# Reading the dense rows in four pieces per role, and VectorE work in another order, in a fused attention and expert kernel

## The chip, the cores and the metric

One core of one Trainium2 chip. The metric is the time of one execution on the device, in microseconds. All work of the 32 sequences is done in one launch.

## What is computed

The input x is 32 x 256 x 128 in float32. The kernel adds causal attention with 16 heads of size 8 and a position bias, and then the best two of eight experts:

```python
h = layernorm(x)
Q, K, V = (h @ W.T split into 16 heads of 8 for W in (W_Q, W_K, W_V))
attn = Q @ K.T / sqrt(8) + slope[head] * min(k - q, 0), masked to k <= q
x = x + concat(softmax(attn) @ V) @ W_O.T
h = layernorm(x); xn = h * rsqrt(mean(h * h) + eps) * ln_w
vals, idx = top_k(xn @ Wg + bg, 2); w = softmax(vals)
x = x + sum over the two experts e of w_e * (silu(xn @ W1a[e] + b1a[e]) * (xn @ W1b[e] + b1b[e]) @ W2[e] + b2[e])
```

## The kernel before

**Two parts.** Part A works through the 32 sequences (called images here, after the name of a buffer): attention, the second layer norm, the router, and the scattering of each token's row to the regions of its two experts in DRAM. Part B runs the experts over tiles of 512 rows and mixes the results. The change touches part A alone.

**Scores on the tensor engine.** A score matmul multiplies a dense operand, 128 partitions of which 96 hold roles of queries or keys (high and low halves of the float32 values, so that three products give float32 precision), by a masked operand, in which each head group's rows are in place and the rest is zero. Both are brought into place by a round trip through DRAM. ScalarE and VectorE make `hi` and `lo` of an image's queries and keys from the projection (L814, L815), SyncE writes them to the DRAM tensor `roles` (`write_roles`, L375, L376, L379), waits for `image_written`, and reads them back: `read_masked` with four DMAs (L359), one per head group, of 24 partitions with two runs of 2 KB each, and `read_dense` with one DMA (L350) of 96 partitions with 4 KB each. There are two such reads per image: `km` and `qd` (masked keys, dense queries) for a first pass that finds the row maxima, and later `qm` and `kd` (masked queries, dense keys) for the pass with the exponential.

**The schedule.** `schedule` runs an `iteration(i, h)` on every engine for i from -3 to 35 and h = 0, 1 (each h is half of the heads). In iteration i TensorE makes the scores of image i + 1 for the maxima (`for_max(0)` to `for_max(2)`), the scores of image i for the exponential (`for_exp`), weighs the values of the half before, transposes the maxima (L946), and, at h = 0 behind `for_max(1)`, projects image i + 2 (`project`). `for_max(0)` at h = 0 waits for `s1_placed`, which counts the landings of km and qd. The pieces for the router are at h = 1 of even i (`transpose_rows`, L874, and `router`) and of odd i (`count_rows`). Three pairs of PSUM banks are shared by the two passes. A bank is free again when VectorE has reduced it (`max_ready`) or ScalarE has taken its exponential (`exp_ready`).

**The order on the queues around the change.** The order is written out by hand, one stream for each engine. SyncE issues at h = 0: the qm and kd read of image i + 1, the maxima rows of image i (L402, `qm<-maxT`), and the roles of image i + 2. At h = 1 it issues the km and qd read of image i + 2 and again the maxima rows. VectorE does in each half: a first router step, `maxima(g, 0)`, a second router step, `weighted_values` (L598, L600: the attention output divided by its denominators, for which it waits on `oq_ps`, the transposes that end the half before), a third router step, statistics (L625 to L551), `maxima(g, 1)`, at h = 1 of even i `scaled_rows` (L642, L645, L647: four normalised row tiles for the router, with result numbers and a second copy), and `maxima(g, 2)`. TensorE's L946 waits for `on_ready`, since it writes the PSUM bank that `weighted_values` reads. `scaled_rows` waits for `scale_ready` and, since it overwrites `xrows`, for `scattered`: the 8 indirect DMAs of GpSimd (L459) with the rows of the group before have landed.

The dense read before:

```python
sp.dma_start(buf[0:ROLES, par, :, :].rearrange("r c s -> r (c s)").bitcast(fp32),
             image[par, first_block:first_block + 3, :, :].rearrange("b (r g) x -> g (b r) x", g=NG)
             ).then_inc(placed, 16)
```

Of the kernel before, what the change touches and what calls it, by code (L numbers as in the profile page):

```python
# [15 lines left out]
def build_program(nc, x_in, wq_in, wk_in, wv_in, wo_in, const_f32, const_bf16, const_dense, const_masked, ln_w_in, wg_in, bg_in, w1a_in, b1_in,  # L16
                  w1b_in, w2_in, b2_in, route_f32, route_bf16, empty_in, result_rows_in, out):
    fp32 = mybir.dt.float32
# [34 lines left out]
    with ctx:  # L53
# [45 lines left out]
        with ExitStack() as part_a:  # L99
            def sba(name, shape, dt):  # L100
                return part_a.enter_context(nc.sbuf_tensor(name, shape, dt))
# [17 lines left out]
            lo = sba("lo", [P, 2, S], fp32r)  # L119
            qd = sba("qd", [P, 2, NC, S], fp32r)  # L120
            kd = sba("kd", [P, 2, NC, S], fp32r)
            qm = sba("qm", [P, 2, 2, NG, 2, S], fp32r)
# [144 lines left out]
            def within(n):  # L267

                return not isinstance(n, int) or 0 <= n < NB

            def placed_by(n, par):

                return 40 * n + (40 if par else 80)

# [27 lines left out]
            def _(sp):  # L302
# [14 lines left out]
                for m in range(2):  # L317
                    for w, buf in enumerate((qd, kd)):
                        sp.dma_start(buf[ROLES:P, m, :, :].rearrange("r c s -> r (c s)").bitcast(fp32),
                                     dense_dram[:, w * NC * S:(w + 1) * NC * S]).then_inc(rows_set, 16)  # L320
                sp.wait_ge(masked_zero, 2)
# [32 lines left out]
                def read_masked(buf, first_block, par, placed):  # L354

                    rows = image[par, first_block:first_block + 3, :, :].rearrange("b (r g) (p x) -> g (b r) p x", g=NG, p=2)
                    for g in range(NG):
                        first = g * ROLES // NG
                        sp.dma_start(buf[first:first + ROLES // NG, par, :, g, :, :].rearrange("r p c s -> r p (c s)").bitcast(fp32),  # L359
                                     rows[g]).then_inc(placed, 16)  # L360

# [19 lines left out]
                def iteration(i, h, even):  # L381
                    par = 0 if even else 1

                    if h == 0 and within(i + 1):
                        sp.wait_ge(image_written, 48 * (i + 2))
                        sp.sem_inc(turn_s, 1)
                        wait(sp, s2_ps, 12 * i)
                        sp.sem_inc(turn_s, 1)
                        read_masked(qm, 0, 1 - par, s2_placed[1 - par])
                        read_dense(kd, 3, 1 - par, s2_placed[1 - par])  # L390
                    if h == 1 and within(i + 2):
                        sp.wait_ge(image_written, 48 * (i + 3))
                        sp.sem_inc(turn_s, 1)
                        wait(sp, s1_ps, 12 * i + 12)
                        sp.sem_inc(turn_s, 1)
                        read_masked(km, 3, par, s1_placed[par])
                        read_dense(qd, 0, par, s1_placed[par])
# [143 lines left out]
            def _(dve):  # L541
# [90 lines left out]
                def scaled_rows(i):  # L632
# [82 lines left out]
                def iteration(i, h, even):  # L715
# [7 lines left out]

                    pick(0)
                    if within(i + 1):
                        maxima(g, 0)
                    pick(1)
                    if h == 0 and within(i - 2):
                        weighted_values(i - 1, 1)
                    if h == 1 and within(i - 1):  # L730
                        weighted_values(i, 0)
                    pick(2)
                    if h == 1:
                        if within(i - 2):
                            save_statistics(i, even)
                        if not isinstance(i, int) or i + 4 < NB:
# [69 lines left out]
            def _(pe):  # L806
                pe.wait_ge(w_loaded, 96)
                pe.wait_ge(wq_scaled, 1)
                pe.wait_ge(wb_scaled, 1)
                pe.wait_ge(rows_set, 16 * 8)  # L810

# [31 lines left out]

                def scores(bank_of, dense, masked, par, p, u, done):

                    for b in range(2):
                        block = slice(0, P) if (u == 0) == (dense is qd) else slice(P, S)
# [4 lines left out]
                        nc.tensor.matmul(bank_of(u, b), dense[:, par, 2 * p + (b if u == 0 else u - 1), block], moving,  # L852
                                         start=False, stop=True, skip_group_check=True).then_inc(done, 1)
# [49 lines left out]
                def iteration(i, h, even):  # L903
# [4 lines left out]
                    def for_max(u):  # L908
                        if within(i + 1):
                            masks_for_max(i, h, u)  # L910
                            if u == 0 and h == 0:
                                pe.wait_ge(s1_placed[1 - par], placed_by(i + 1, 1 - par))
                            scores(bank1, qd, km, 1 - par, h, u, s1_ps)

                    def for_exp(u):
                        if within(i):
                            masks_for_exp(i, h, u)
                            if u == 0:
                                if h == 0:
                                    pe.wait_ge(s2_placed[par], placed_by(i, par))  # L920
                                pe.wait_ge(max_placed[h], 16 * (i + 1))
                            scores(bank2, kd, qm, par, h, u, s2_ps)

# [396 lines left out]
def layout_constants():  # L1320
# [17 lines left out]
    for c in range(NC):  # L1338
        for g in range(NG):
            slope = float(slopes[NG * c + g])  # L1340
            for k in range(S):
# [4 lines left out]
                k_rows[4 + 2 * g, c, k], k_rows[5 + 2 * g, c, k] = high, value - high  # L1346
    dense = np.concatenate([q_rows.reshape(32, -1), k_rows.reshape(32, -1)], 1).astype(np.float32)
    masked = np.concatenate([km_rows.reshape(2, -1), qm_rows.reshape(2 * NG, -1)], 0).astype(np.float32)
# [42 lines left out]
```

## Time and profile before

| what | value |
|---|---|
| runs shown, lowest, median, highest | 1166.96, 1171.35, 1172.6 us |
| time of the profiled execution | 1182.27 us |
| its span in the profile | 1180.4 us |
| mean granted TensorE clock | 0.923 of full speed |
| TensorE busy | 962.4 us (82% of the span) |
| VectorE busy | 732.5 us (62%) |
| ScalarE busy | 506.6 us (43%) |
| GpSimd busy | 359.7 us (30%) |
| part A | about 24 to 708 us of the span |
| part B, its main loop | about 763 to 1138 us |

The span is cut in 40 slices on the page, so one digit stands for 29.5 us. In the rows further down, PE is TensorE, PEld its weight loads, DVE VectorE, ACT ScalarE, POOL GpSimd, SP SyncE; `<-` behind idle time names what ended it. A granted clock of 1.0 is 2.4 GHz, 0.5 is 1.2 GHz.

### The profile page before, as it was taken

The numbers are of one execution on the slowest core, as the hardware profiler recorded it, in microseconds if no ns is written. First come the engines' busy times: TensorE is split into PE (matmuls) and PEld (weight loads), VectorE is DVE, ScalarE is ACT, GpSimd is POOL, SyncE is SP. The second block draws the span as 40 slices with busy tenths as digits, with TensorE's granted clock in tenths as the row PEclk, the third lists the DMA queues.
The fourth block names the chain that finished last, engine by engine and source line by source line (L and its number), as shares of the span: only waits on it lengthen the run. The fifth ranks groups of instructions, "written<-read, shape, count | busy, mean of one in ns | idle before, by whom it ended". The sixth has DMA issues, their size and how long they took to land. (4 is left out here: it accounts for less than half of the span.)

```text
span 1180.4 us, 25451 instructions
## 1 busy us (share of the span) xinstructions
PE 962.4 (82%) x7236; PEld 727.3 (62%) x7237; DVE 732.5 (62%) x2005; ACT 506.6 (43%) x958; POOL 359.7 (30%) x467
## 2 busy tenths in 40 slices
PE   1388898988898989889889883299999999999940
PEld 0255565655665656556656552288888888888830
DVE  3355586866777677668757564265665656566638
ACT  0044454544454444445435450244444444444425
POOL 3000113421442243134213235224444333334430
PEclk9688999999999999989989895599999999999975
DMA  5544434434443443334354340621111112111139
GB/s 133 159 141 137 138 129 129 146 113 142 136 135 123 137 137 134 114 127 139 119 186 136 118 165 31 209 56 55 55 56 56 55 55 62 56 54 54 37 106 347
DMA packets 96995, 136.28 MB, mean 115 GB/s; under 512 B 12453, under 2 KB 67109, under 8 KB 96613
## 3 DMA queue, kind: packets, MB, share of 16 engines
q1 hardware_dynamic: 87864, 116.87, 31.4%
q0 software_dynamic: 9088, 18.89, 4.7%
q8 instruction: 21, 0.34, 0.1%
q14 instruction: 22, 0.17, 0.0%
HBM read 86.43 MB, written 52.72 MB: 118 GB/s over the span
## 5 line engine op out<-in xcount | busy, mean ns | idle before, releaser
L580 DVE TENSOR_REDUCE negmax<-sc 128x2 f32<-128x512 f32 (+1 forms) x384 | 246.8, 685 | 149.6 <-PE sc L852 144.7
L496 ACT ACTIVATE pk<-sc 128x512 f32<-128x512 f32 x384 | 209.0, 600 | 73.3 <-PE sc L852 70.0
L1290 PE MATMUL ab_ps<-xhl,w_now 128*128 128x512 f32 x936 | 235.4, 401 | 3.2 <-DVE w_now L1249 2.7
L1153 POOL DMA_INDIRECT expert_outputs<-ys,result_now x156 | 149.3, 957 | 245.8 <-DVE ys L1255 208.2
L852 PE MATMUL sc<-km,qd 128*128 128x512 f32 x384 | 147.8, 467 | 69.8 <-DMA qd<-roles 69.8
L1290 PEld LDWEIGHTS ab_ps<-xhl,w_now 128*128 128x128 f32 x936 | 170.8, 189 | 36.9 <-DVE w_now L1249 4.0
L1181 ACT ACTIVATE sa<-ab_ps,bias_now 128x512 f32<-128x512 f32 x156 | 107.5, 689 | 191.2 <-PE ab_ps L1290 188.3
L1226 DVE SCALAR_TENSOR_TENSOR hT<-ab_ps,bias_now,sa 128x512 f32<-128x512 f32 x156 | 117.0, 750 | 99.9 <-ACT sa L1181 79.9
L1311 PEld LDWEIGHTS y_psb<-w,hT 128*128 128x128 f32 x1248 | 145.3, 192 | 4.7 <-issue 1.4
L852 PE MATMUL sc<-qm,kd 128*128 128x512 f32 x384 | 146.6, 463 | 0.0
L1311 PE MATMUL y_psb<-w,hT 128*128 x1248 | 145.7, 275 | 1.0 <-DVE hT L1226 1.0
L423 POOL TENSOR_SCALAR var_eps<-mean_var 128x2 f32<-128x2 f32 x32 | 6.1, 190 | 417.7 <-DVE mean_var L551 417.7
L502 ACT COPY oT<-x 128x512 f32<-128x512 f32 x64 | 37.5, 586 | 208.2 <-PE x L865 208.2
L459 POOL DMA_INDIRECT expert_inputs<-xrows,slot_now x112 | 109.2, 975 | 41.5 <-issue 41.5
L852 PEld LDWEIGHTS sc<-km,qd 128*128 128x128 f32 x384 | 63.6, 198 | 87.4 <-DMA qd<-roles 80.1
L823 PE MATMUL sc<-cb 128*128 128x256 bf16 x512 | 99.1, 275 | 0.0
L862 PE MATMUL x<-pk,va 128*32 128x256 f32 x1024 | 90.4, 429 | 0.0
L820 PE MATMUL sc<-cb 128*128 128x512 bf16 x256 | 80.8, 399 | 0.0
L852 PEld LDWEIGHTS sc<-qm,kd 128*128 128x128 f32 x384 | 65.2, 197 | 12.5 <-issue 2.2
L823 PEld LDWEIGHTS sc<-cb 128*128 128x128 bf16 x512 | 45.1, 99 | 19.7 <-issue 15.4
L865 PE MATMUL x<-pk,va 128*32 128x128 f32 x1024 | 56.4, 295 | 0.0
L1255 DVE TENSOR_TENSOR ys<-y_psb,b 128x512 f32<-128x512 f32 x39 | 27.0, 692 | 44.4 <-PE y_psb L1311 44.4
(131 smaller groups left out, 1171.7 us busy)
## 6 DMA issues: line engine op xcount, KB each, us to landing
roles<-hi SPq DMA_DIRECT2D x64, 256.0 KB
km<-roles SPq DMA_DIRECT2D x128, 96.0 KB
qd<-roles SPq DMA_DIRECT2D x32, 384.0 KB
qm<-roles SPq DMA_DIRECT2D x128, 96.0 KB
kd<-roles SPq DMA_DIRECT2D x32, 384.0 KB
xg<-expert_inputs SPq DMA_DIRECT2D x39, 264.0 KB, 2.9
roles<-lo SPq DMA_DIRECT2D x32, 256.0 KB
yg<-expert_outputs SPq DMA_DIRECT2D x32, 256.0 KB, 4.2
```

Of the source, the lines that this page charges most:

```text
L459: nc.gpsimd.indirect_dma_start(xs_dram, bass.IndirectOffsetOnAxis(slots[:, choice, t:t + 1], 0), rows[:, t, choice, :], None).then_inc(sca ...
L496: nc.scalar.activation(out.rearrange("p g q -> p (g q)"), bank2(u, b), ACT.Exp).then_inc(exp_ready, 1)
L580: reduce(dst, src, AX.X, ALU.max, negate=True).then_inc(max_ready, 1)
L820: nc.tensor.matmul(bank, ident_bf, pattern, start=True, stop=False, skip_group_check=True)
L823: nc.tensor.matmul(diag, ident_bf, pattern[:, 0:2 * P], start=True, stop=False, skip_group_check=True)
L852: nc.tensor.matmul(bank_of(u, b), dense[:, par, 2 * p + (b if u == 0 else u - 1), block], moving, start=False, stop=True, skip_group_check ...
L862: nc.tensor.matmul(X[1][32 * head:32 * head + 32, c * S:(c + 1) * S], va[:, par, 0, first_head + head, :], pk0[:, p, c, head, :], start=Tr ...
L1153: nc.gpsimd.indirect_dma_start(ys_dram, bass.IndirectOffsetOnAxis(result_now[:, 1 - s, t:t + 1], 0), ys[:, 1 - s, t, :], None).then_inc(y_ ...
L1181: nc.scalar.activation(sa[:, c % 2, :], ab_ps[c % 2][0][:, :], ACT.Silu, bias=bias_now[:, s, c:c + 1]).then_inc(silu_ready, 1)
L1226: stt(hT[:, s, c, :], ab_ps[c % 2][1][:, :], bias_now[:, s, FC + c:FC + c + 1], sa[:, c % 2, :], ALU.add, ALU.mult).then_inc(h_ready, 1)
L1290: last_i = nc.tensor.matmul(ab_ps[c % 2][ab][:, :], w1_now[:, s, wpart, ab, c * P:(c + 1) * P], xhl[:, s, xpart, :], start=m == 0, stop=m ...
L1311: last_i = nc.tensor.matmul(y_psb[o][:, t * D:(t + 1) * D], hT[:, o, c, t * P:(t + 1) * P], w2[:, bass.ds(e[0] * F + c * D, D)], start=c = ...
```

## The change

Three edits.

1. `qd` and `kd` become one tile `dense`, in which for a partition, a buffer and a half of the heads the two channels of queries stand beside the two of keys. `read_dense` is now four DMAs (one for each head group), each of 24 partitions with two runs of 2 KB, the form of the masked reads. The semaphores count 8 DMAs a read and no longer 5 (`placed_by`). The constant rows of both are set with two DMAs of 32 rows of 8 KB in place of four of 4 KB.
2. On VectorE `weighted_values` stands ahead of the first router step and of `maxima(g, 0)` in every half.
3. `scaled_rows` is cut in two. Its four scaling instructions and its waits for `scale_ready` and `scattered` stand behind the statistics, ahead of `maxima(g, 1)`. The two copies (`rows_twice`) stay where they were.

```diff
-            qd = sba("qd", [P, 2, NC, S], fp32r)
-            kd = sba("kd", [P, 2, NC, S], fp32r)
+            dense = sba("dense", [P, 2, 2, 2, 2, S], fp32r)
...
-                return 40 * n + (40 if par else 80)
+                return 64 * n + (64 if par else 128)
...
-                def read_dense(buf, first_block, par, placed):
-
-                    sp.dma_start(buf[0:ROLES, par, :, :].rearrange("r c s -> r (c s)").bitcast(fp32),
-                                 image[par, first_block:first_block + 3, :, :].rearrange("b (r g) x -> g (b r) x", g=NG)
-                                 ).then_inc(placed, 16)
+                def rows_of(w, par):
+
+                    return image[par, 3 * w:3 * w + 3, :, :].rearrange("b (r g) (p x) -> g (b r) p x", g=NG, p=2)
+
+                def read_dense(w, par, placed):
+
+                    for g in range(NG):
+                        first = g * ROLES // NG
+                        sp.dma_start(dense[first:first + ROLES // NG, par, :, w, :, :].rearrange("r p c s -> r p (c s)").bitcast(fp32),
+                                     rows_of(w, par)[g]).then_inc(placed, 16)
...
                     last.then_inc(xf_ready, 2)
+
+                def rows_twice(i):
+
+                    rows, _ = rows_and_slots(i)
                     nc.vector.tensor_copy(rows[:, :, :, D].bitcast(u32), result_row[:, bass.ds(2 * i - 8, RT), :])
...
-                    pick(0)
-                    if within(i + 1):
-                        maxima(g, 0)
-                    pick(1)
                     if h == 0 and within(i - 2):
                         weighted_values(i - 1, 1)
                     if h == 1 and within(i - 1):
                         weighted_values(i, 0)
-                    pick(2)
+                    pick(0)
+                    if within(i + 1):
+                        maxima(g, 0)
+                    pick(1, 2)
...
+                    if h == 1 and picks_at(i, even):
+                        scaled_rows(i)
                     if h == 0 and within(i + 3):
                         normalise(i + 3)
                     pick(3)
...
                     if h == 1 and picks_at(i, even):
-                        scaled_rows(i)
+                        rows_twice(i)
```

SyncE, the last km and qd read of the program and what stands around it (`roles<-lo` is the end of an image's write, `qm<-maxT` the maxima rows). Before:

```order
L379 DMA roles<-lo 128x2x256
L359 DMA km<-roles 24x2x512 x4
L350 DMA qd<-roles 96x1x1024
L402 DMA qm<-maxT 2x8x256
L359 DMA qm<-roles 24x2x512 x4
```

Now:

```order
L382 DMA roles<-lo 128x2x256
L362 DMA km<-roles 24x2x512 x4
L355 DMA dense<-roles 24x2x512 x4
L405 DMA qm<-maxT 2x8x256
L362 DMA qm<-roles 24x2x512 x4
```

The single `qd` read has become four `dense` reads, and the maxima rows are queued behind all eight.

VectorE, h = 1 of an even i in the steady loop: the second layer norm's statistics (`mv`) end the half before, then the new half begins. Before:

```order
L614 BN_STATS stats<-xs 128x6
L620 BN_AGGR mv<-stats 128x2 x2
...
L580 TENSOR_REDUCE negmax<-sc 128x4
...
L598 RECIPROCAL rden<-x 128x16
L600 TENSOR_TENSOR on<-x,rden 128x128
```

Now:

```order
L617 BN_STATS stats<-xs 128x6
L623 BN_AGGR mv<-stats 128x2 x2
...
L601 RECIPROCAL rden<-x 128x16
L603 TENSOR_TENSOR on<-x,rden 128x128
...
L583 TENSOR_REDUCE negmax<-sc 128x4
```

The reciprocal and the division (`rden`, `on`) have moved ahead of the two reductions of `maxima(g, 0)`.

VectorE, the same half somewhat later, from the statistics of the next image (`mean_var`) to `maxima(g, 2)`; the four scalings of `xrows` and the two reductions of `maxima(g, 1)` are shown once each. Before:

```order
L551 BN_AGGR mean_var<-stats 128x2 x2
...
L580 TENSOR_REDUCE negmax<-sc 128x2
...
L642 TENSOR_SCALAR xrows<-xs,mv_all,scale 128x128
...
L645 COPY xrows<-result_row 128x8
L647 COPY xrows<-xrows 128x4x128
...
L580 TENSOR_REDUCE negmax<-sc 128x2
```

Now:

```order
L554 BN_AGGR mean_var<-stats 128x2 x2
...
L645 TENSOR_SCALAR xrows<-xs,mv_all,scale 128x128
...
L583 TENSOR_REDUCE negmax<-sc 128x2
...
L652 COPY xrows<-result_row 128x8
L654 COPY xrows<-xrows 128x4x128
...
L583 TENSOR_REDUCE negmax<-sc 128x2
```

The four scalings stand ahead of the pair of reductions, the two copies behind it.

## Rows read from the trace of the kernel before

**Rows 1.** the profile's page, its first line

```profile
span 1180.4 us, 25451 instructions
```

**Rows 2.** stretches: busy us (instructions) by engine, clock, DMA share, GB/s

```profile
23.50:105.90 82.40, 49.43 (x317) 30.79 (x318) 34.97 (x85) 22.07 (x46) 4.21 (x9) 0.79 0.45 142
105.90:588.80 482.90, 427.93 (x3648) 289.04 (x3647) 344.11 (x1103) 235.05 (x492) 137.53 (x214) 0.96 0.41 132
588.80:658.50 69.70, 58.46 (x459) 39.78 (x458) 42.49 (x135) 29.66 (x63) 18.32 (x25) 0.88 0.46 151
```

**Rows 3.** TensorE's waits, 23.5 to 105.9 us (total us, times, longest)

```profile
PE sc L852 <- DMA qd<-roles: 31.3, 4, 12.4
```

**Rows 4.** TensorE's waits, 105.9 to 588.8 us

```profile
PE sc L852 <- DMA qd<-roles: 33.4, 13, 3.7
PE x L946 <- DVE on L600: 12.3, 10, 1.2
PE x L874 <- DVE xrows L642: 3.8, 11, 0.4
```

**Rows 5.** TensorE's waits, 588.8 to 658.5 us

```profile
PE x L874 <- DVE xrows L642: 5.9, 2, 5.5
PE sc L852 <- DMA qd<-roles: 4.3, 2, 2.7
```

**Rows 6.** stretches from one image's projection to the next, columns of rows 2

```profile
286.70:305.00 18.30, 16.78 (x156) 11.37 (x155) 14.55 (x49) 9.73 (x22) 5.92 (x11) 1.00 0.37 116
305.00:326.90 21.90, 19.41 (x154) 13.02 (x153) 14.51 (x47) 10.27 (x23) 6.65 (x8) 0.92 0.45 146
...
345.10:365.80 20.70, 17.81 (x154) 12.26 (x153) 14.56 (x47) 9.91 (x22) 6.65 (x8) 1.00 0.46 152
```

**Rows 7.** order of time, an even iteration: start, length, instruction, [idle before]

```profile
307.01 0.40 SPq L375 DMA_DIRECT2D roles<-hi  x1
...
312.41 1.56 SPq L359 DMA_DIRECT2D km<-roles  x4
...
314.02 0.66 SPq L350 DMA_DIRECT2D qd<-roles  x1
...
321.35 0.73 PE L852 MATMUL sc<-km,qd 128*128 128x512 f32 x2 [2.02 <-DMA qd<-roles]
```

**Rows 8.** the DMA engines behind those reads, columns of rows 2

```profile
314.00:316.00 2.00, 1.65 (x12) 1.10 (x10) 2.00 (x8) 1.35 (x3) 0.66 (x1) 1.00 0.64 176
316.00:317.00 1.00, 1.00 (x9) 0.98 (x10) 1.00 (x3) 0.28 (x1) 0.00 (x0) 1.00 0.24 82
...
317.60:319.00 1.40, 1.40 (x14) 1.23 (x13) 0.72 (x4) 0.97 (x2) 0.00 (x0) 1.00 0.39 123
```

**Rows 9.** order of time, second half of an odd iteration

```profile
293.92 1.29 DVE L580 TENSOR_REDUCE negmax<-sc 128x4 f32<-128x512 f32 x2
...
295.13 0.25 DVE L598 RECIPROCAL rden<-x 128x16 f32<-128x16 f32 x1
295.41 0.29 DVE L600 TENSOR_TENSOR on<-x,rden 128x128 f32<-128x128 f32 x1
...
295.85 0.38 PE L946 MATMUL x<-cf,parts 128*16 128x128 f32 x2 [1.23 <-DVE on L600]
```

**Rows 10.** order of time, VectorE and GpSimd in the even iteration

```profile
311.36 0.96 POOL L459 DMA_INDIRECT expert_inputs<-xrows,slot_now  x1 [0.30 <-issue]
...
313.21 0.25 DVE L551 BATCH_NORM_AGGREGATE mean_var<-stats 128x2 f32<-128x6 f32 x2 [0.15 <-DVE stats L547]
313.59 1.29 DVE L580 TENSOR_REDUCE negmax<-sc 128x2 f32<-128x512 f32 x2
...
314.80 1.11 DVE L642 TENSOR_SCALAR xrows<-xs,mv_all,scale 128x128 f32 x4
...
315.96 0.66 PE L874 MATMUL x<-cf,xrows 128*128 128x128 f32 x4 [0.35 <-DVE xrows L642]
```

**Rows 11.** VectorE's waits, 105.9 to 588.8 us

```profile
DVE negmax L580 <- PE sc L852: 87.0, 54, 4.9
```

More of the change, by code:

```diff
@@ L119, in build_program @@
             lo = sba("lo", [P, 2, S], fp32r)
-            qd = sba("qd", [P, 2, NC, S], fp32r)
-            kd = sba("kd", [P, 2, NC, S], fp32r)
+            dense = sba("dense", [P, 2, 2, 2, 2, S], fp32r)
+            QUERIES, KEYS = 0, 1
             qm = sba("qm", [P, 2, 2, NG, 2, S], fp32r)
@@ L317, in _ @@
                 for m in range(2):
-                    for w, buf in enumerate((qd, kd)):
-                        sp.dma_start(buf[ROLES:P, m, :, :].rearrange("r c s -> r (c s)").bitcast(fp32),
-                                     dense_dram[:, w * NC * S:(w + 1) * NC * S]).then_inc(rows_set, 16)
+                    sp.dma_start(dense[ROLES:P, m, :, :, :, :].rearrange("r p w c s -> r (p w c s)").bitcast(fp32),
+                                 dense_dram).then_inc(rows_set, 16)
                 sp.wait_ge(masked_zero, 2)
@@ L346, in load_more, with read_masked @@
                         sp.dma_start(xs_dram[E * REGION * CHUNK:, :], empty_in[E * CHUNK:, :]).then_inc(empty_filled, 16)
-                def read_dense(buf, first_block, par, placed):
-                    sp.dma_start(buf[0:ROLES, par, :, :].rearrange("r c s -> r (c s)").bitcast(fp32),
-                                 image[par, first_block:first_block + 3, :, :].rearrange("b (r g) x -> g (b r) x", g=NG)
-                                 ).then_inc(placed, 16)
-                def read_masked(buf, first_block, par, placed):
-                    rows = image[par, first_block:first_block + 3, :, :].rearrange("b (r g) (p x) -> g (b r) p x", g=NG, p=2)
+                def rows_of(w, par):
[5 more added lines that the diff above has]
+                                     rows_of(w, par)[g]).then_inc(placed, 16)
+                def read_masked(buf, w, par, placed):
                     for g in range(NG):
@@ L359, in read_masked @@
                         sp.dma_start(buf[first:first + ROLES // NG, par, :, g, :, :].rearrange("r p c s -> r p (c s)").bitcast(fp32),
-                                     rows[g]).then_inc(placed, 16)
+                                     rows_of(w, par)[g]).then_inc(placed, 16)
                 def write_roles(n, par):
@@ L388, in iteration @@
                         sp.sem_inc(turn_s, 1)
-                        read_masked(qm, 0, 1 - par, s2_placed[1 - par])
-                        read_dense(kd, 3, 1 - par, s2_placed[1 - par])
+                        read_masked(qm, QUERIES, 1 - par, s2_placed[1 - par])
+                        read_dense(KEYS, 1 - par, s2_placed[1 - par])
                     if h == 1 and within(i + 2):
@@ L395, in iteration @@
                         sp.sem_inc(turn_s, 1)
-                        read_masked(km, 3, par, s1_placed[par])
-                        read_dense(qd, 0, par, s1_placed[par])
+                        read_masked(km, KEYS, par, s1_placed[par])
+                        read_dense(QUERIES, par, s1_placed[par])
                     n, p = i + h, 1 - h
@@ L809, in _ @@
                 pe.wait_ge(wb_scaled, 1)
-                pe.wait_ge(rows_set, 16 * 8)
+                pe.wait_ge(rows_set, 16 * 6)
                 def project(par):
@@ L842, in masks_for_exp, with scores @@
                         mask(bank2(u, b), causalT, u, 0)
-                def scores(bank_of, dense, masked, par, p, u, done):
+                def scores(bank_of, w, masked, par, p, u, done):
                     for b in range(2):
-                        block = slice(0, P) if (u == 0) == (dense is qd) else slice(P, S)
+                        block = slice(0, P) if (u == 0) == (w == QUERIES) else slice(P, S)
                         if u == 0:
@@ L851, in scores @@
                             moving = masked[:, par, p, 2 * b:2 * b + 2, u - 1, :]
-                        nc.tensor.matmul(bank_of(u, b), dense[:, par, 2 * p + (b if u == 0 else u - 1), block], moving,
+                        nc.tensor.matmul(bank_of(u, b), dense[:, par, p, w, b if u == 0 else u - 1, block], moving,
                                          start=False, stop=True, skip_group_check=True).then_inc(done, 1)
@@ L912, in for_max @@
                                 pe.wait_ge(s1_placed[1 - par], placed_by(i + 1, 1 - par))
-                            scores(bank1, qd, km, 1 - par, h, u, s1_ps)
+                            scores(bank1, QUERIES, km, 1 - par, h, u, s1_ps)
                     def for_exp(u):
@@ L921, in for_exp @@
                                 pe.wait_ge(max_placed[h], 16 * (i + 1))
-                            scores(bank2, kd, qm, par, h, u, s2_ps)
+                            scores(bank2, KEYS, qm, par, h, u, s2_ps)
                     for_max(0)
@@ L1346, in layout_constants @@
                 k_rows[4 + 2 * g, c, k], k_rows[5 + 2 * g, c, k] = high, value - high
-    dense = np.concatenate([q_rows.reshape(32, -1), k_rows.reshape(32, -1)], 1).astype(np.float32)
+    dense = np.stack([m.reshape(32, 2, 2 * S) for m in (q_rows, k_rows)], 2).reshape(32, -1).astype(np.float32)
     masked = np.concatenate([km_rows.reshape(2, -1), qm_rows.reshape(2 * NG, -1)], 0).astype(np.float32)
```

## The prediction

> **What bounds the kernel now.** I read the page's head first and then the busy times by stretch. The profiled execution took 1182.27 us with a span of 1180.4 [rows 1]. The edits touch part A alone, so three stretches matter: the first four images (82.4 us), the 24 of the steady schedule (482.9 us, 20.1 each) and the last three projections (69.7 us) [rows 2]. In the steady stretch TensorE is busy for 427.9 of 482.9 us, VectorE for 344.1, ScalarE for 235.1. TensorE's granted clock is 0.96 there. A busy engine at a lowered clock is not all work, so I take the cost of the clock off: 482.9 x 0.04 is 19 us by the rounded row. In one even iteration the clock is 0.92 over 21.9 us, 1.75 us lost, and in the odd ones it is 1.00 [rows 6]. I take 17 us for the stretch, which leaves 427.9 - 17 = 411 us of work at full clock, 17.1 us an image.
>
> The waits of TensorE say where the other 55 us are: 33.4 us for the landing of the km and qd read, 12.3 us at L946 for VectorE's division, 3.8 us at L874 for the scaled rows [rows 4]. The same landing costs 31.3 us in the first stretch [rows 3] and 4.3 in the third [rows 5]. TensorE is the bound, and what keeps it from running through is above all one DMA.
>
> The order of time shows why that read is late [rows 7]. The four masked reads are issued from 312.41 to 313.97, the dense read from 314.02 to 314.68, and TensorE goes on at 321.35, after 2.02 us of waiting: 8.9 us after the first issue. The windows over the DMA engines tell the two kinds of read apart [rows 8]. From 314 to 316 us, while masked packets run, 64% of the 16 engines are busy at 176 GB/s. From 316 to 317 it is 24% at 82 GB/s: about 4 of 16 engines. The dense read is 384 KB (393,216 bytes), and at 82 GB/s it needs 4.8 us. That is the tail for which TensorE waits.
>
> **The dense read in four pieces.** Each piece has the form of a masked read (24 partitions, two runs of 2 KB), 96 KB each, and the same total. Its price is in the rows of that read: SyncE issues four in 1.56 us [rows 7], and by 316.0, 3.6 us after the first issue, the DMA load has fallen to that of the dense read alone [rows 8]. At the 176 GB/s of the masked window 393,216 bytes take 2.2 us. So the eight reads end near 316.0 + 2.2 = 318.2, 5.8 us after the first issue and 3.1 us sooner than now. TensorE asked at 321.35 - 2.02 = 319.33, so the wait goes, with 1.1 us to spare. If the four ran only at 123 GB/s, the rate of the window in which masked and dense packets mix [rows 8], they would take 3.2 us and end at 319.2, still in time. The other end is no gain at all, 321.35.
>
> The Trainium skill bears on whether the spread happens ("DMA: Bandwidth & Descriptors", Queues, rings and completion order): the number of engines is the largest k up to 16 that divides the slowest dimension of both sides. By it the old read (96 against 4 head groups) gets 4 and a piece of the new one (24 against 24) gets 12; the trace agrees for the first with its 24%.
>
> A rule of the same page speaks against the edit (Anatomy of one DMA): every DMA has a fixed cost of about 2.0 us. If it were paid in turn, three more DMAs would put the landing 6 us later than with one, and the estimate by that page would be a loss. The trace speaks for an overlap: four masked reads of 1.56 us of issuing are through 3.6 us after the first.
>
> What the edit adds: three more issues per read, 1.56 us against 0.66, so 0.9 us of SyncE. Behind them stand the maxima rows (L402), which now go out 0.9 us later. Today they follow a read that occupies 4 engines to 321 us, so I expect them to land no later than now; SyncE has time, since its issues around a read take under 6 us of 18 to 22. In an even iteration the roles are written from 307.01 and read from 312.41, 5.4 us later [rows 7], while the older dense read of kd may still be under way. If that crossing is the reason, the gap shrinks too; I count nothing for it. The constant rows at the start (two DMAs for four) lie under other loads: nothing.
>
> In the steady stretch I take away the whole 33.4 us, and the 17 us of lowered clock with it: the odd iterations, which have no such wait, run at 1.00, and of the even ones some lose the clock (0.92) and some don't (1.00) [rows 6]. At the start four images wait for the chain from projection to landing, 7.8 us each [rows 3]. The landing is 3.1 us sooner in each, and they keep waiting for the rest; nothing for the clock. That is -12. In the third stretch 4.3 us go [rows 5] and, of the 8.4 us that a clock of 0.88 costs over 69.7 us [rows 2], half: -8.
>
> **Weighted values first.** Ten times in the steady stretch TensorE waits 1.23 us at L946 [rows 4, 9]: VectorE reduces a pair of banks (1.29 us from 293.92), then does the reciprocal and the division (0.25 and 0.29 us). Ahead of the reductions they end 1.29 us sooner, and the 12.3 us go. The price is that `maxima(g, 0)` ends 0.57 us later in every half. Its bank is wanted by `for_exp(1)`, a few matmuls on. What covers it is that VectorE itself waits for scores before its reductions, 87.0 us in 24 images, 1.8 us a half [rows 11].
>
> **Scaled rows ahead of the second maxima.** L874 waits 0.35 us for them [rows 10], 3.8 us in all [rows 4]. Started at 313.46 (end of L551) and not at 314.80 they are 1.3 us sooner: -3.8. The second maxima come 1.1 us later in these halves. There is also a wait that moves: the last scatter of the group before ends on GpSimd at 312.32 and has landed by 314.80 at the latest, as L642 starts right behind the reductions [rows 10]. The earlier place may wait 0 to 1.3 us there, with the second and third maxima queued behind it on VectorE and TensorE behind those. I put it in the next term.
>
> **What is late next.** VectorE. It is busy for 344.1 us and idle for 138.8, of which 87.0 is waiting for scores and 51.8 is other waits and gaps. 344.1 + 51.8 is 395.9 us, 16.5 us an image, against TensorE's 17.1. So the two run nearly level, and with TensorE's pauses gone small waits must appear. No row prices them. From below, none; from above, 1.2 us an image, the size of what VectorE's order costs an odd iteration today [rows 9]. I take 0.5 us, nearer to none, since an odd iteration without that wait runs 18.30 us with 16.78 busy and otherwise 0.3 idle [rows 6]: 24 x 0.5 = +12.
>
> **The sum.** Steady: -33.4 - 17 - 12.3 - 3.8 + 12 = -54.5, so 428.4 us, 17.85 an image. Start -12, third stretch -8, the last halves of part A -1. Together -75.5. Against the profiled 1182.3 that is 1106.8. The profiled execution is 0.93% above the median of 1171.35, so the forecast is 1106.8 x 1171.35 / 1182.27 = 1097 us.
>
> **Rivals.** (a) VectorE takes over as the bound: 1.2 us come back in an image and not 0.5, over some 28 images +20, so 1127, or 1116 on the median's scale. For it speaks the 16.5 against 17.1 us; against it the slack of three pairs of banks. (b) The read does not get faster, because the pieces do not spread or their fixed costs add up: then only the two VectorE edits act, -12.3 - 3.8, partly eaten by the later maxima; some 1172, or 1161. Rows 8 speak against it. (c) The read gets faster, but with heavier traffic than in this one iteration a third of the waits and of the lowered clock stays: +17, so 1124, or 1113. (d) Slower than before: the scatter wait. `scaled_rows` now holds both later maxima behind the landing of the rows that GpSimd sent. Fourteen groups write `xrows`, so the edit loses once that wait costs more than 75.5 / 14 = 5.4 us in each. One such wait exists, 5.5 us in the third stretch [rows 5]. With 6.5 us in each it would be 1106.8 + 91 = 1198, or 1187. Against it: at 314.80 the rows had landed.
>
> **Chances.** Forecast with its bounds (1079 to 1109) 0.70, (a) 0.15, (c) 0.07, (b) 0.05, (d) 0.03. The low end is no new waits and a quarter more at the start, as its clock rises (-12 - 5, and 1090 x 0.9908). To hold 8 in 10, the range reaches over (c) and (a): 1079 to 1120. About 0.5%, 6 us, is what can be told from no change. Faster 0.95, same 0.02, slower 0.03.
>
> **What would show it.** Right: TensorE's wait for the read gone from the steady stretch, the granted clock there at 0.99 or more, no window of 24% behind a read, L946 and L874 without waits, 17.5 to 18.2 us an image. Wrong: waits of TensorE at L823 or L820 for `negmax` of over 0.5 us an image (then a), a landing still 8 us behind the first issue (b), or VectorE idle at the scaled rows until GpSimd's scatter lands (d).

## The result, and the profile after

| | median | lowest to highest | runs |
|---|---|---|---|
| before | 1169.15 us | 1163.49 to 1172.6 | 4 |
| after | 1135.24 us | 1130.2 to 1140.71 | 4 |

The change saves 2.9%: the ratio is 0.9715 with a 95% interval of 0.9652 to 0.9779. The forecast of 1097 us and its range up to 1120 both lie below the time. The profiled execution took 1140.71 us with a span of 1138.9 us. Between the two profiled executions lie 41.5 us of span, between the medians 33.9 us: the tables by stretch show the larger difference. Ratios leave out an execution that took over 1.5% more than the fastest of its kernel; below that is one, of E5.

**By stretches.** The same three stretches, cut at the same projections, columns of [rows 2]:

```profile
23.20:91.50 68.30, 48.08 (x311) 30.96 (x317) 34.88 (x84) 22.00 (x46) 4.26 (x9) 0.85 0.58 171
91.50:552.80 461.30, 418.92 (x3599) 295.23 (x3647) 341.73 (x1103) 235.00 (x492) 136.52 (x213) 0.96 0.46 139
552.80:614.50 61.70, 52.30 (x453) 37.82 (x458) 42.10 (x135) 29.70 (x63) 19.30 (x26) 0.94 0.55 168
```

| stretch | before | after | change | forecast |
|---|---|---|---|---|
| first four images | 82.4 | 68.3 | -14.1 | -12 |
| 24 steady images | 482.9 | 461.3 | -21.6 | -54.5 |
| last three projections | 69.7 | 61.7 | -8.0 | -8 |
| rest of the span behind them | 521.9 | 524.4 | +2.5 | -1 |

The span fell by 41.5 us where 75.5 were forecast, and 32.9 of the missing 34 us lie in the steady stretch. There the granted clock is 0.96 as before.

**The waits there.** TensorE's in the steady stretch, beside [rows 4] (total us, times, longest; L882 is the old L874, L828 and L831 write the masks):

```profile
PE x L882 <- DVE xrows L645: 27.5, 10, 4.9
PE sc L828 <- issue: 5.5, 35, 0.2
PE sc L828 <- DVE negmax L583: 2.1, 13, 0.2
PE sc L831 <- DVE negmax L583: 1.9, 9, 0.2
```

The wait for the dense read (33.4 us) is gone, the one at the old L946 (12.3 us) too. In their place stands one that was 3.8 us: TensorE waits for the scaled rows, 2.75 us each. The 5.5 us of `issue` at L828 are not to be counted with them: this trace has 3599 matmuls in the stretch and the one before 3648, so some records of these matmuls are missing, and where all are there (E4, E8) this row does not appear. VectorE's waits say for what the scaled rows are late:

```profile
DVE xrows L645 <- DMA expert_inputs<-xrows,slot_now: 36.9, 10, 5.8
```

`scaled_rows` waits 3.7 us in each group for the scatter of the group before. In the first four images TensorE's wait for the read is 17.7 us where it was 31.3 [rows 3]:

```profile
PE sc L860 <- DMA dense<-roles: 17.7, 4, 9.5
```

**One odd and two even iterations**, columns of [rows 6]:

```profile
263.70:280.70 17.00, 16.32 (x153) 11.37 (x154) 14.16 (x48) 9.53 (x21) 4.95 (x10) 1.00 0.46 134
280.70:304.90 24.20, 20.58 (x152) 14.46 (x153) 14.74 (x48) 10.11 (x22) 7.63 (x9) 0.86 0.41 126
403.60:423.80 20.20, 17.36 (x152) 12.46 (x153) 14.58 (x48) 10.10 (x23) 7.64 (x9) 1.00 0.49 152
```

The odd ones run in 17.0 us (18.3 before). The even ones take 20.2 us, and some 24 where the clock falls, which it does in five of the twelve. Each time it falls within 2 us of the end of TensorE's wait for the scaled rows. Behind the wait of 2.97 us that ends at 294.3 us:

```profile
294.30:295.80 1.50, 1.24 (x9) 0.96 (x10) 1.50 (x4) 0.70 (x2) 0.00 (x0) 1.00 0.00 0
295.80:302.60 6.80, 6.80 (x43) 4.79 (x45) 4.61 (x16) 1.26 (x3) 0.00 (x0) 0.50 0.40 116
```

**The scatter.** The order of time around the even iteration at 280.7 us (start, length, instruction, idle before). `slot_now` holds the places to which the rows go, and GpSimd can't begin before it:

```profile
276.02 0.17 DVE L708 CAST slot_now<-slot 128x8 uint32<-128x8 f32 x1
...
278.63 0.20 POOL L453 TENSOR_TENSOR scale<-dev 128x4 f32<-128x4 f32 x1
279.42 1.06 POOL L462 DMA_INDIRECT expert_inputs<-xrows,slot_now  x1 [0.59 <-issue]
...
286.66 1.55 SPq L362 DMA_DIRECT2D km<-roles  x4
288.26 1.62 SPq L355 DMA_DIRECT2D dense<-roles  x4
...
288.38 0.95 POOL L462 DMA_INDIRECT expert_inputs<-xrows,slot_now  x1 [0.30 <-issue]
...
289.04 0.25 DVE L554 BATCH_NORM_AGGREGATE mean_var<-stats 128x2 f32<-128x6 f32 x2 [0.15 <-issue]
293.18 1.11 DVE L645 TENSOR_SCALAR xrows<-xs,mv_all,scale 128x128 f32 x4 [3.90 <-DMA expert_inputs<-xrows,slot_now]
...
294.35 0.66 PE L882 MATMUL x<-cf,xrows 128*128 128x128 f32 x4 [2.97 <-DVE xrows L645]
```

GpSimd needs 9.9 us for its eight indirect DMAs (279.42 to 289.33). Their rows land later still: VectorE goes on 3.85 us after the last of them ended. In the order of time before, the last one ended at 312.32 and VectorE started the scaled rows at 314.80 without waiting [rows 10].

**The read itself did what was wanted.** The windows over the DMA engines around that read, columns of [rows 2], beside [rows 8]:

```profile
286.50:288.00 1.50, 1.34 (x34) 0.92 (x24) 1.47 (x6) 0.18 (x1) 1.20 (x2) 1.00 0.30 92
288.00:290.00 2.00, 2.00 (x13) 1.39 (x12) 1.13 (x7) 1.72 (x4) 1.46 (x4) 1.00 0.75 212
290.00:292.00 2.00, 1.38 (x10) 0.90 (x8) 0.00 (x0) 1.35 (x3) 0.48 (x1) 1.00 0.68 209
292.00:293.00 1.00, 0.00 (x0) 0.00 (x0) 0.00 (x0) 0.00 (x0) 0.00 (x0) 1.00 0.09 27
```

75% and 68% of the engines are busy at 212 and 209 GB/s, and from 292.0 on there is little left. There is no tail at 24%. By the trace's events of DMAs this read has landed 6.5 us after its first issue; over the 24 steady images it is 5.7 to 7.2 us, 6.1 in the middle (before it was 7.8 to 10.1 us, and 8.9 in the iteration of [rows 7]). No one waits for it any more in the steady stretch.

### The profile page after: what moved, and what is told of

It reads as the page before. It is cut to its first block and busy times, and to the rows that moved or that the text cites. A ratio compares the mean times of both kernels' runs of the same rounds, so it can differ in the third digit from the quotient of the medians.

```text
span 1138.9 us, 25577 instructions
## 1 busy us (share of the span) xinstructions
PE 947.2 (83%) x7172; PEld 733.4 (64%) x7237; DVE 729.7 (64%) x2005; ACT 506.9 (45%) x958; POOL 359.7 (32%) x467
## 5 line engine op out<-in xcount | busy, mean ns | idle before, releaser
L860 PE MATMUL sc<-km,dense 128*128 128x512 f32 x384 | 148.3, 468 | 17.7 <-DMA dense<-roles 17.7
L860 PE MATMUL sc<-qm,dense 128*128 128x512 f32 x384 | 145.9, 462 | 0.0
L831 PE MATMUL sc<-cb 128*128 128x256 bf16 x512 | 101.1, 276 | 2.4 <-DVE negmax L583 2.4
L870 PE MATMUL x<-pk,va 128*32 128x256 f32 x1024 | 85.9, 409 | 0.0
L860 PEld LDWEIGHTS sc<-km,dense 128*128 128x128 f32 x384 | 64.8, 197 | 30.5 <-DMA dense<-roles 20.0
L828 PE MATMUL sc<-cb 128*128 128x512 bf16 x192 | 65.5, 397 | 10.1 <-issue 7.6
L860 PEld LDWEIGHTS sc<-qm,dense 128*128 128x128 f32 x384 | 64.2, 194 | 11.1 <-issue 0.6
L831 PEld LDWEIGHTS sc<-cb 128*128 128x128 bf16 x512 | 45.1, 99 | 25.2 <-issue 15.6
L873 PE MATMUL x<-pk,va 128*32 128x128 f32 x1024 | 54.0, 284 | 0.0
```

The costliest lines, as they stand in the source:

```text
L828: nc.tensor.matmul(bank, ident_bf, pattern, start=True, stop=False, skip_group_check=True)
L831: nc.tensor.matmul(diag, ident_bf, pattern[:, 0:2 * P], start=True, stop=False, skip_group_check=True)
L860: nc.tensor.matmul(bank_of(u, b), dense[:, par, p, w, b if u == 0 else u - 1, block], moving, start=False, stop=True, skip_group_check=Tru ...
L870: nc.tensor.matmul(X[1][32 * head:32 * head + 32, c * S:(c + 1) * S], va[:, par, 0, first_head + head, :], pk0[:, p, c, head, :], start=Tr ...
```

## The experiments

Each ratio is to the kernel before on the same chip, with its 95% interval. E1, E2, E3 and E5 ran on one chip (before: 1166.51 us there), E4, E6, E7 and E8 on a second (1162.91), E9 and E10 on a third (1183.51).

**E1, the dense read alone.** VectorE's order is the old one.

```diff
-                    if h == 0 and within(i - 2):
-                        weighted_values(i - 1, 1)
-                    if h == 1 and within(i - 1):
-                        weighted_values(i, 0)
                     pick(0)
                     if within(i + 1):
                         maxima(g, 0)
-                    pick(1, 2)
+                    pick(1)
+                    if h == 0 and within(i - 2):
+                        weighted_values(i - 1, 1)
+                    if h == 1 and within(i - 1):
+                        weighted_values(i, 0)
+                    pick(2)
...
-                    if h == 1 and picks_at(i, even):
-                        scaled_rows(i)
...
-                        rows_twice(i)
+                        scaled_rows(i)
```

> Edit 1 alone: the dense rows in four pieces, VectorE's order as before. Theory S (scatter): with the read no longer late, the even iterations wait for the landing of GpSimd's rows of the group before, wherever the scaled rows stand; odd iterations keep their 1.2 us at the transposes of the maxima. So nearly the gain of the whole change: 0.97 to 0.98 of before, 1137 to 1147 us, and TensorE's wait for the scaled rows at 15 to 30 us. Rival P (place): the early place of the scaled rows makes that wait, since the second maxima are held behind it; here it would be 5 us or less and the time 1115 us or less. The prediction's own sum for this edit (-33.4 - 17 - 12 - 8, some waits back) gives 1100 to 1115 us.

Measured: 1119.67 us, 0.9593 [0.9541, 0.9645]. That is faster than the whole change, and between what the two theories gave. Its steady stretch, and TensorE's waits in it:

```profile
92.10:531.60 439.50, 404.61 (x3600) 285.46 (x3647) 344.82 (x1103) 235.15 (x492) 137.49 (x214) 0.99 0.48 146
```

```profile
PE x L949 <- DVE on L603: 12.3, 10, 1.2
PE x L877 <- DVE xrows L645: 9.6, 11, 4.0
```

The scatter wait is there, but small (the 15 to 30 us expected by theory S were too many), and the clock is low only once. So edit 1 alone brings 43 us in the steady stretch, and with the two edits to VectorE's order 22 of them are gone again. About 15 of the 22 are clock: it stood at half for 37.5 us of the changed kernel's stretch and for 6.8 us of this one. The rest are waits, 27.5 us in place of 9.6 and 12.3.

**E2, weighted values first, alone; E3, the earlier scaled rows alone**, each on the kernel before. Their edits are the second and the third part of the diff above the prediction.

> Edit 2 alone: weighted values ahead of the first maxima. The prediction's sum: 12.3 us less, 1157 us, with no wait left at the transposes of the maxima. Theory S adds that the read of the dense rows is still late in every even iteration, since its chain starts at the projection; an odd iteration that runs 1.2 us faster shortens nothing of the next chain, so the 12 us should stay gained: 1155 to 1162 us. Rival: the time comes back as a longer wait for the read, 1167 to 1171 us.

> Edit 3 alone: scaled rows ahead of the second maxima. The prediction's sum: -3.8 us and no wait of TensorE for the scaled rows; 1165 to 1170 us. Theory S: in the kernel before the rows landed about when this place asks for them, 0.2 to 0.7 us after the statistics end, so no more than half of the 3.8 us is won and nothing can be told from no change: 1166 to 1172 us. Rival P: the second maxima, held behind a wait, cost more: 1172 to 1180 us.

Measured: E2 1150.47 us, 0.9859 [0.98, 0.9917]; E3 1163.67 us, 0.9976 [0.9937, 1.0015]. E2 was faster than expected: in its trace TensorE's waits for the read shrank too (14.5 us in its steady stretch), with 11.4 us at the scaled rows in exchange; why they shrank, no run tested. E3 alone changes nothing that can be told. The waits of both, E2 first:

```profile
PE sc L851 <- DMA qd<-roles: 14.5, 15, 2.1
PE x L873 <- DVE xrows L642: 11.4, 11, 1.7
```

```profile
PE sc L858 <- DMA qd<-roles: 24.1, 13, 2.8
PE x L952 <- DVE on L600: 12.3, 10, 1.2
...
PE x L880 <- DVE xrows L642: 1.7, 3, 0.8
```

**E5, edits 1 and 2 without edit 3.** It asks whether the place of `scaled_rows` makes the wait.

```diff
-                    if h == 1 and picks_at(i, even):
-                        scaled_rows(i)
                     if h == 0 and within(i + 3):
                         normalise(i + 3)
...
-                        rows_twice(i)
+                        scaled_rows(i)
```

> Edits 1 and 2, edit 3 undone: the scaled rows behind the second maxima, as before. Theory S: the same scatter lands at the same time, TensorE still stands at the transposes of the scaled rows for 2.5 to 3 us in each even iteration, and the time is that of the whole change within 0.5%: 1130 to 1141 us. Rival P: without the early place the wait is gone, and the time is 1100 to 1110 us.

Measured: 1135.72 us (1123.14 to 1143.44), 0.969 [0.9612, 0.9768]: the whole change without its third edit is as slow as the whole change, within the noise. So it is edit 2 that takes back what E1 had more. The wait stands in the old place as well, here in the execution of 1143.44 us, the slowest of its four (E1 shows it in that place in a fast one, with 9.6 us), so moving the instruction is not what made it:

```profile
PE x L876 <- DVE xrows L645: 28.3, 11, 4.5
```

**E4, the whole change with two buffers for rows and slots**, so that `scaled_rows` waits for a scatter one group older. The loop body is four iterations and no longer two. **E6** does the same to the kernel before, **E7** to E5.

```diff
-            xrows = sba("xrows", [P, RT, 2, ROW], fp32)
+            xrows = [sba(f"xrows{i}", [P, RT, 2, ROW], fp32) for i in range(2)]
...
-                        wait(dve, scattered, 64 * (i - 4))
+                        wait(dve, scattered[group_of(i)],
+                             32 * (i - 4) if group_of(i) == 0 else 32 * (i - 6))
...
-                with eng.Fori(STEADY, NB - 6, 2) as i:
-                    for h in range(2):
-                        iteration(i, h, even=True)
-                    for h in range(2):
-                        iteration(i + 1, h, even=False)
+                with eng.Fori(0, (NB - 6 - STEADY) // 4, 1) as trip:
+                    i = trip * 4 + STEADY
+                    for k in range(4):
+                        phase[0] = STEADY + k
+                        for h in range(2):
+                            iteration(i + k if k else i, h, even=k % 2 == 0)
```

> The whole change, with two buffers for the scattered rows and their slots, used in turn by the groups (the steady loop is unrolled to four iterations for that). Theory S: the wait for the scatter of the group before is what took back the gain, so TensorE's 36 us for the scaled rows fall under 6 us, the lowered clock that followed these waits goes with them, and the time is 1078 to 1095 us. Rival V (VectorE or PSUM banks as next bound): the wait moves to TensorE's bank masks, over 1 us an image, and the time stays above 1110 us.

> Control: the kernel before with the same two buffers and the same unrolled loop. Theory S: there the late read of the dense rows bounds the even iterations and the scatter has landed in time, so nothing but the 3.8 us at the scaled rows and about 5 us in the one iteration with a late scatter can go: 1155 to 1168 us. If two buffers alone gave 20 us or more, the read would not have been the bound.

> Edits 1 and 2 with two buffers, edit 3 undone. It prices edit 3 when no scatter wait stands in its way: TensorE waits at the transposes of the scaled rows for what VectorE does first, 0.3 to 1.3 us in each even iteration, so 4 to 14 us more than the same with edit 3 if the early place is worth what the prediction said (3.8 us) or more; 1080 to 1105 us.

Measured: E4 1096.45 us, 0.9443 [0.9382, 0.9504]; E6 1171.63 us, 1.0067 [1.003, 1.0104]; E7 1102.88 us, 0.9488 [0.9431, 0.9546]. Without the scatter wait the change is worth 5.6% and not 2.9%; the forecast was 6.3%, and that the time itself is that of the forecast owes something to a chip on which the kernel before was faster. E4 came 1.5 us above its expected range: the wait is gone, but the stops described below are new. E6 came 3.6 us above its range: on the kernel before the same buffers bring nothing, since no one waited for the scatter there, and with the longer loop it is 0.7% slower. E4 in its steady stretch, then one odd and one even iteration together, then what is left of waits:

```profile
91.00:513.30 422.30, 409.20 (x3648) 285.53 (x3647) 341.59 (x1103) 234.21 (x492) 136.90 (x213) 1.00 0.50 152
...
256.80:291.30 34.50, 34.01 (x308) 23.84 (x307) 28.98 (x95) 19.52 (x42) 12.29 (x20) 1.00 0.49 153
```

```profile
PE x L961 <- DVE on L608: 7.4, 3, 3.1
...
DVE rden L606 <- issue: 12.2, 4, 4.4
```

The pair takes 34.5 us with 34.0 busy: TensorE runs through. Three times VectorE stands 3.6 to 4.4 us for nothing that the profile shows, and TensorE behind it, where the loop of four iterations starts over. E7 suggests that edit 3 is worth some 6 us once the scatter is out of the way (1102.88 against 1096.45, four executions of each).

**E8, the whole change with GpSimd's order turned.** `scale_group` (nine small operations) stands ahead of `inverse_deviation`, which waits for VectorE, so the scatter can start sooner.

```diff
-                    if h == 1 and (not isinstance(i, int) or i + 4 < NB):
-                        inverse_deviation(i + 4)
                     if h == 1 and not even and (not isinstance(i, int) or 3 <= i < LAST - 1):
                         scale_group(i + 1)
+                    if h == 1 and (not isinstance(i, int) or i + 4 < NB):
+                        inverse_deviation(i + 4)
```

> The whole change with one thing moved on GpSimd: the scales of the next group are computed ahead of the reciprocal deviation of the next image, so that they begin when their input is there, about 1.0 us sooner, and with them the eight scatters behind them. A dose of theory S: the scatter's rows land 1 us sooner against the iteration, TensorE's waits for the scaled rows shrink from 2.8 to 1.8 us each (36 to some 23 us in all) and some lowered clock goes: 1108 to 1125 us. If the wait were not GpSimd's chain, nothing would change: 1130 to 1140 us.

Measured: 1105.61 us, 0.9502 [0.9444, 0.956], 2.4 us below its range. With one buffer and the old loop, 1.05 us sooner on GpSimd, the clock is at 1.00 and the wait is 1.15 us:

```profile
93.70:523.30 429.60, 410.69 (x3648) 285.18 (x3646) 340.89 (x1103) 234.97 (x492) 138.13 (x214) 1.00 0.49 149
```

```profile
PE x L882 <- DVE xrows L645: 11.5, 10, 3.5
```

**E9, E8 and the statistics sooner.** `scale_group` in turn waits for `save_statistics` on VectorE (the copies to `mv_all` and `var_now`). That is now ahead of `maxima(g, 0)`.

```diff
                     if h == 1 and within(i - 1):
                         weighted_values(i, 0)
+                    if h == 1 and within(i - 2):
+                        save_statistics(i, even)
                     pick(0)
...
                     if h == 1:
-                        if within(i - 2):
-                            save_statistics(i, even)
```

> The whole change, GpSimd's scales ahead of its reciprocal deviation, and on VectorE the saving of the statistics (the input of those scales) ahead of the first maxima instead of behind them: another 1.3 us sooner for GpSimd's eight scatters. Second dose of theory S: the wait for the scaled rows, still 1.0 to 1.3 us in each even iteration with the first dose, goes, and the steady iterations run at 17.0 and 17.5 us in turn as with two buffers, but without that kernel's stalls at the loop's edge: 1085 to 1096 us. If it stays at 1105 us, the wait does not hang on when the scatters begin.

Measured: 1091.91 us, 0.922 [0.9198, 0.9242]: as expected, and the fastest of all. The scatter starts 0.93 us after the slots (3.23 in the changed kernel):

```profile
262.46 0.17 DVE L708 CAST slot_now<-slot 128x8 uint32<-128x8 f32 x1
...
263.57 1.06 POOL L462 DMA_INDIRECT expert_inputs<-xrows,slot_now  x1 [0.18 <-issue]
...
275.97 1.11 DVE L645 TENSOR_SCALAR xrows<-xs,mv_all,scale 128x128 f32 x4 [0.26 <-issue]
```

```profile
94.50:508.90 414.40, 399.71 (x3599) 284.48 (x3646) 343.13 (x1102) 233.45 (x491) 138.85 (x215) 1.00 0.52 154
```

**E10, the whole change with the read held back.** In even iterations SyncE issues the km and dense read only when the scatter has landed. It asks whether the rows land late because the read runs beside them.

```diff
                         wait(sp, s1_ps, 12 * i + 12)
                         sp.sem_inc(turn_s, 1)
+                        if even and (not isinstance(i, int) or i >= 6):
+                            sp.wait_ge(scattered, 64 * (i - 4))
+                            sp.sem_inc(turn_s, 1)
```

> The whole change, with SyncE made to wait in even iterations for the scatter of the group before ahead of the read of masked keys and dense queries, so that the two never run together. Theory C (the read's packets delay the scatter's): the scatter's rows, now 2.5 to 3.5 us behind the end of GpSimd's last instruction, land 1.3 to 1.5 us behind it, and the waits for the scaled rows shrink by 1.5 to 2 us each, to about 13 us in all; in return the read comes 4 us later and TensorE waits for it, so the time is no better: 1125 to 1150 us. Rival: the landing is as late without the read beside it, and the waits stay at 36 us.

Measured: 1127.69 us, 0.9524 [0.9499, 0.9548]. The rows land sooner without the read beside them: the scatter's last instruction starts at 280.86 and runs 0.96 us, and VectorE goes on 1.69 us after its end (3.85 us in the changed kernel), ahead of most of the read:

```profile
280.86 0.96 POOL L465 DMA_INDIRECT expert_inputs<-xrows,slot_now  x1 [0.30 <-issue]
283.23 1.55 SPq L362 DMA_DIRECT2D km<-roles  x4
283.51 1.11 DVE L648 TENSOR_SCALAR xrows<-xs,mv_all,scale 128x128 f32 x4 [1.76 <-DMA expert_inputs<-xrows,slot_now]
```

What comes back is a wait for the read that is now late. TensorE's waits and the steady stretch:

```profile
PE sc L863 <- DMA dense<-roles: 10.5, 11, 1.4
PE x L885 <- DVE xrows L648: 9.6, 10, 1.9
```

```profile
92.30:533.40 441.10, 406.13 (x3599) 284.49 (x3646) 341.69 (x1103) 235.00 (x492) 136.92 (x213) 1.00 0.49 145
```

Two waits of 1.0 us stand where one of 2.75 us stood, and the clock is 1.00 and not 0.96. The pair of iterations is about as long as in the changed kernel's undisturbed places (37.2 against 37.5 us), so of the 20 us by which this stretch is shorter most are those of the clock.

## Why the forecast missed

**The loop that closes over four engines.** From one group of rows to the next the chain goes: scaled rows (VectorE), transposes (TensorE), router and slots (VectorE), GpSimd's scatter, its landing, and again scaled rows, since there is one buffer. One turn is two iterations. Medians over nine groups of each kernel, from the order of time (the landing from the trace's events of DMAs); for the changed kernel the four turns over which the clock was not lowered (37.1 to 38.0 us; the other five took 40.5 to 42.1):

| kernel | rows to slots | slots to scatter | scatter | to landing | landing to rows | one turn |
|---|---|---|---|---|---|---|
| before | 25.4 | 3.03 | 9.92 | 1.55 | 0.89 | 40.8 |
| E1 | 20.8 | 3.04 | 9.92 | 2.26 | 0.38 | 36.45 |
| after, clock held | 21.0 | 3.23 | 9.92 | 3.0 | 0.37 | 37.5 |
| E8 | 21.0 | 2.18 | 9.92 | 2.44 | 0.37 | 35.9 |
| E9 | 21.0 | 0.93 | 9.94 | 2.28 | 0.37 | 34.6 |
| E10 | 22.3 | 3.24 | 9.94 | 1.32 | 0.37 | 37.2 |

The last column but one tells who is late. At 0.37 us VectorE starts as soon as the rows have landed; before, it came later than that. The forecast for the steady stretch, 428.4 us, is a turn of 35.7 us. The chain with the scatter's 9.92 us in it takes 36.45 us in E1 and 37.5 after the change. The earlier read did shorten its first part (25.4 to 20.8 us, some of it clock); edit 2 takes nothing more out of it (21.0), since the 1.2 us that it saves TensorE were not what the slots waited for. That also explains why E1 is better than the whole change: E1 already turns at the chain's pace, and edit 2 makes its odd iteration 1.2 us shorter. The read then comes 7.2 and not 8.5 us after the scatter's start, the rows land later for it (E10 shows that they land later because of the read), and the time saved returns as one wait in the even iteration. That the clock falls because of this wait is read from the order of events, the fall each time at the end of such a wait, and from E8, E9 and E10, in whose steady stretch mostly shorter waits go with a clock of 1.00.

**Point by point.**

- *The read in four pieces: right.* Forecast 5.8 us after the first issue, measured 6.1; the wait is gone. The crossing with an older read, for which nothing was counted, fits: the gap from the roles' first write to the read is 3.9 us (282.78 to 286.66), 5.4 before [rows 7]. The Trainium skill's fixed cost of about 2.0 us a DMA ("DMA: Bandwidth & Descriptors", Anatomy of one DMA), which that section gives for DMAs issued from GpSimd, is not paid in turn by these, which SyncE issues: eight reads land 6.1 us after the first issue where five took 8.9. The rule on the number of engines stands on the same page under "Why a DMA increments its semaphore by 16 and not by 1" and not under the heading that the prediction names; 12 of 16 would be 75%, and the windows show 75 and 68%.
- *First and third stretch: right in size*, -14.1 and -8.0. At the start the wait for the read fell by 13.6 us (31.3 to 17.7). In the third stretch the wait for the read went and the clock rose from 0.88 to 0.94, as forecast, while the wait for the scaled rows did not shrink.
- *Weighted values first: its wait went*, 12.3 us. Together with edit 1 the 12 us were not gained, since the chain set the pace; alone, edit 2 gained 16 us (E2).
- *The wrong step is the bound on the scatter wait*, "the earlier place may wait 0 to 1.3 us there", put into another term. It was read at the old pace, where the rows had landed 0.6 us before they were used (314.17 against 314.80). The forecast took 4.5 us out of each pair of iterations (54.5 / 12), and that margin was not carried along. The wait measured 2.75 us a group on TensorE, 27.5 us in all, and E5 shows it in the old place too. Rival (d) named the mechanism, but tied it to edit 3 and gave it a chance only as a loss from 5.4 us a group on. It acted below that. Its sign of being wrong, VectorE idle at the scaled rows until the scatter lands, is what came.
- *The 17 us of lowered clock: not gained*, 461.3 x 0.04 is 18.5 us. The step held that the clock comes back when the waits for the read go. It does when no long waits take their place (E1, E8, E9, E10: 0.99 to 1.00).
- *VectorE "late next", +12 us: too much.* In E9, with nothing else in the way, the steady stretch is 414.4 us against 411 of work (E4 and E8, at a clock of 1.00, are busy for 409.2 and 410.7). With the small waits that the sum kept (5.5 us) the forecast had 17.4 us there, and 3.4 are real. Rival (a) is out.

The sum again: 411 us of work, 27.5 for the scaled rows, 18.5 for the clock, and 4.3 left over for small waits are 461.3. The forecast had 411 and 17.4. The errors of +46 and -13 make the 32.9 us.

Rivals (b) and (c) are out: the wait for the read is gone, and the clock that stays low has another cause.

## What to carry to other kernels

When a wait goes, look for chains that close over one buffer and add up their full turn, DMA landings and queue time of a slow engine included; compare it with the pace that you forecast, not with today's. A margin of 0.6 us in a turn of 40.8 us was a wait of 2.75 us in one of 37.5. The cheapest cure was not the second buffer, but 2.3 us taken out ahead of the slowest link by two reordered blocks (E9).

## What the runs showed of the hardware

- *A scatter's landing depends on the read beside it.* The last rows of GpSimd's eight indirect DMAs land 1.31 to 1.36 us behind the last instruction when the read is issued 11.3 us after the scatter's start (E10), 1.7 to 2.4 us at 9.6 (E9), 2.2 to 2.4 at 8.5 (E1), 2.2 to 2.8 at 8.4 (E8) and 2.5 to 3.5 at 7.2 (after). The scatter's own 9.92 us don't change.
- *The granted clock fell behind the longer waits.* In the steady stretch of the changed kernel it fell to 1.2 GHz five times, for 6.8 us (once 10.3), each time within 2 us of the end of TensorE's wait for the scaled rows. Those waits were of 2.4 to 4.9 us; five others, of 2.0 to 2.75 us, passed without it, so the length of the wait alone does not tell. With two waits of 1.0 us in each pair of iterations (E10) the clock was 1.00 over the stretch. The price of one fall was 3.4 us, 6.8 us at half the clock; the even iteration at 280.7 us took 4.0 us more than the one at 403.6, since its wait was longer too.
- *A longer loop body may not be free.* With four iterations in it VectorE stood three times for 3.6 to 4.4 us at the loop's edge (E4). The kernel before got 0.7% slower (E6), with the second buffer and the longer loop together. What VectorE waits for, the profile doesn't show, and no run tested it.
